# Attention of a vision tower on one core: values placed straight behind the next pair's scores, and odd heads' probability copies ahead of exponentials

## The edit

On TensorE, at each even head but 0, the values of the pair before move from behind the head's projection and turn to straight behind the scores. On ScalarE, at each odd head but 5, the copy of the turned probabilities moves ahead of the exponentials. Nothing is added or taken out.

```diff
 # TensorE, image()
                         scores(b, hd // 2 + 1)
                     elif hd == HEADS - 2 and not last:
                         scores(b + 1, 0)
+                    if hd and hd % 2 == 0:
+                        values(b, hd // 2 - 1)
                     if hd < 2 * AHEAD:
                         (project_k if hd % 2 else project_q)(b, AHEAD + hd // 2)
...
                         project_v(1, 1, 6)
-                    if hd and hd % 2 == 0:
-                        values(b, hd // 2 - 1)
                     if hd < 2 and not first:
 # ScalarE, image()
                         (copy_q if hd % 2 else copy_k)(b + 1, (hd - 2 * AHEAD - 1) // 2)
+                    if hd % 2 and hd != 2 * AHEAD - 1:
+                        copy_probs(b, hd)
                     if 0 < hd < HEADS - 2:
                         exps(b, hd + 2)
...
                         copy_x(b + 1)
-                    if hd:
+                    if hd and (hd % 2 == 0 or hd == 2 * AHEAD - 1):
                         copy_probs(b, hd)
```

## The program it belongs to

```python
h = tok(x)                                        # (4, 256, 192)
qkv = layernorm(h) @ W_qkv.T                      # 3 x 12 heads x 64
q, k, v = heads(qkv)
logits = jnp.einsum('bhtd,bhsd->bhts', q, k) / SCALE
att = jax.nn.softmax(logits, axis=-1)
o = jnp.einsum('bhts,bhsd->bhtd', att, v)
h = h + cat(o) @ W_out.T
h = h + ffn(layernorm(h))
```

## The kernel as it stood

| quantity | value |
|---|---|
| median of 3 runs (range) | 432.47 us (429.43 to 432.66) |
| profiled execution, its own time | 432.91 us |
| its span in the trace | 430.7 us |
| PE busy | 380.6 us (88%) |
| VectorE (DVE) busy | 243.0 us (56%) |
| ScalarE (ACT) busy | 173.6 us (40%) |
| GpSimd (POOL) busy | 146.6 us (34%) |
| granted TensorE clock, mean | 0.952 |
| PE's share of the chain that ended last | 73% |
| 142 to 176 us, in attention: PE / DVE / ACT busy | 32.83 / 23.82 / 25.03 us of 34.00 |

### One profiled run, no edit

How to read it: one execution, slowest core, us unless ns; L and a number is a source line. 1 busy time by engine, 2 the same in 40 slices (tenths; PEclk the granted TensorE clock), 3 DMA queues, 4 the chain that set the end, 5 groups by cost and what they waited for, 6 DMA issues and landing times.

```text
span 430.7 us, 6957 instructions
## 1 busy us (share of the span) xinstructions
PE 380.6 (88%) x2390; PEld 312.6 (73%) x2390; DVE 243.0 (56%) x679; ACT 173.6 (40%) x462; POOL 146.6 (34%) x129
## 2 busy tenths in 40 slices
PE   0697896999999999997999788768999999999985
PEld 0443665867877877875787556767899899899884
DVE  2500556886686587578457699612374564664520
ACT  1152234787678488668245311002232232232221
POOL 7777083002463142000030034230534534435124
PEclk9998569899999999999889899997999999999999
DMA  7960000002355000000000011139248358253022
GB/s 188 360 238 6 1 1 2 1 2 75 101 221 189 0 0 0 1 2 0 2 0 2 0 49 51 48 104 329 82 101 252 100 159 249 84 177 78 3 22 23
DMA packets 14825, 35.54 MB, mean 83 GB/s; under 512 B 3728, under 2 KB 10368, under 8 KB 13520
## 3 DMA queue, kind: packets, MB, share of 16 engines
q1 hardware_dynamic: 8656, 24.73, 17.2%
q0 software_dynamic: 6144, 10.48, 9.9%
HBM read 27.48 MB, written 7.75 MB: 82 GB/s over the span
## 4 chain that ended last, share of the span: by engine, by line
PE 73%; DVE 11%; ACT 6%; issue 4%; DMA 3%; SPq 2%; POOL 1%; ACTq 0%; POOLq 0%; DVEq 0%
PE bank L905 11%; PE bank L496 8%; PE bank L500 5%; PE bank L497 5%; PE bank L499 5%; PE bank L498 5%; PE bank L674 5%; PE bank L658 4%; PE bank L646 4%; PE bank L759 4%; PE bank L547 2%; PE bank L833 2%; DVE cmp L1483 2%; DMA trash_no<-in_trash_no 1%; ACT prob L1010 1%
## 5 line engine op out<-in xcount | busy, mean ns | idle before, releaser
L1090 ACT ACTIVATE gate<-bank 128x320 f32<-128x320 f32 (+1 forms) x60 | 28.2, 470 | 79.6 <-PE bank L500 79.5
L1400 DVE TENSOR_TENSOR he<-gate,bank 128x320 f32<-128x320 f32 x48 | 23.4, 488 | 61.4 <-ACT gate L1090 61.4
L905 PE MATMUL bank<-w2e,he 128*128 128x192 f32 (+1 forms) x288 | 50.0, 330 | 2.0 <-issue 1.1
L461 POOL DMA_INDIRECT out_tokens<-ye,wn x24 | 36.6, 1525 | 38.6 <-ACT ye L1121 30.1
L905 PEld LDWEIGHTS bank<-w2e,he 128*128 128x128 f32 (+1 forms) x288 | 43.5, 172 | 6.9 <-issue 4.9
L1010 ACT ACTIVATE prob<-bank,negmax 128x256 f32<-128x256 f32 x96 | 44.5, 472 | 7.9 <-DVE negmax L1271 7.9
L1271 DVE TENSOR_REDUCE negmax<-bank 128x2 f32<-128x512 f32 x48 | 33.0, 687 | 12.4 <-PE bank L646 12.1
L359 POOL DMA_INDIRECT g<-in_x,idx_s x32 | 31.4, 982 | 10.4 <-issue 9.4
L471 POOL TENSOR_SCALAR we<-raw 128x3072 fp32r<-128x3072 f32 x6 | 16.5, 2748 | 51.6 <-PE bank L500 45.1
L658 PE MATMUL bank<-ident,prob 128*128 128x128 f32 x192 | 30.3, 281 | 3.1 <-ACT prob_t L1019 3.0
L496 PE MATMUL bank<-xd_hi,we 128*128 128x320 f32 x96 | 31.0, 323 | 1.8 <-DVE xd_lo L1512 1.8
(11 more groups left out here) (226 smaller groups left out, 886.0 us busy)
## 6 DMA issues: line engine op xcount, KB each, us to landing
raw<-in_w SPq DMA_DIRECT2D x8, 1536.0 KB, 7.6
w2e<-in_w SPq DMA_DIRECT2D x6, 576.0 KB, 6.0
slots_in<-empty POOLq DMA_DIRECT2D x4, 645.0 KB, 4.0
xd<-slots_in SPq DMA_DIRECT2D x8, 258.0 KB, 5.0
raw<-in_w POOLq DMA_DIRECT2D x4, 384.0 KB, 3.5
w2e<-in_wqkv SPq DMA_DIRECT2D x1, 1152.0 KB, 7.7
wq_rest<-in_wqkv SPq DMA_DIRECT2D x1, 1152.0 KB, 10.3
w2e<-in_w POOLq DMA_DIRECT2D x2, 576.0 KB, 5.5
```

The costliest lines, as they stand in the source:

```text
L461: nc.gpsimd.indirect_dma_start(out=out, out_offset=bass.IndirectOffsetOnAxis(ap=wn[0:rows, par, s, 1:2].bitcast(I32), axis=0), in_=ye[0:ro ...
L905: t = mm(bank[0:rows, 2 + (3 * par + s) % 2, 0:D], he[:, m, s * P:s * P + rows], w2e[:, par, m], start=(m == 0), stop=(m == FM - 1))
```

## Forecast, written ahead of the run

Attention was taken as bound by TensorE's own list; 7 pairs losing 0.72 us each gave 5.0 us, the other terms about zero or roughly cancelling, for 437.5 us, between 431.5 and 442.0.

## Timing with the edit

New time over old: 1.0208, so slower.

| quantity | before | after |
|---|---|---|
| median (runs) | 431.07 us (4) | 440.7 us (4) |
| range | 429.43 to 432.66 us | 439.75 to 445.09 us |
| profiled execution, its own time | 432.91 us | 440.48 us |
| its span in the trace | 430.7 us | 438.3 us |
| granted TensorE clock, mean | 0.952 | 0.957 |

The changed kernel is slower: ratio 1.0208, 95% interval 1.0145 to 1.027. Whether it is slower by more than 2% the interval leaves open.

What follows compares the result with a forecast made beforehand.

Steps and rivals of the forecast that it cites:

- Bound: Attention: TensorE's own list bounds it, so only waits opened or closed there and costs of shape following shape count.
- Heads 2 and 8: Pairs where no V product fills the gap: moving values costs 1.01 us, regains 0.29; 7 x 0.72 = 5.0 us lost.
- the 1.96: Earliest start of the odd head's turn after the even head's, in us, set by ScalarE's copy behind two exponentials plus signal.
- Which way back is the longer: Between two turns: ScalarE's trip, 1.96 us, was called longer than projection to projection, 0.92 us.
- Heads 4 and 10: Pairs where the V product fills most of the gap but ScalarE's copies bunch up: counted as about zero.
- Fewer changes of shape: Scores and values back to back on TensorE save one shape change, 0.2 us, at the remaining pairs.
- ScalarE's lateness: At the remaining pairs, a loss from ScalarE being late, said to roughly cancel the 0.2 us shape saving.
- The other side: Strongest opposing case, attention: waits stay hidden, 20 pairs keep 0.19 us each, 3.8 us, giving 428.7 us; over 1% faster: 0.12.

## Review

### Why the prediction was right in direction and too low in size

The prediction was 437.5 us, between 431.5 and 442.0, with a loss of over 1% as the likeliest outcome (0.55); the changed kernel took 440.7 us. Some words first. Heads go in pairs, an even and an odd one. The scores of a pair are its Q times K, its values the turned (transposed) probabilities times V. For each head TensorE also projects Q or K of a later pair and turns the head's probabilities; at some heads it projects V too (a V product). Times from scores to scores are those from one pair's scores to the next pair's, and an inner image is the second or third of the four.

The main cause: the values of a pair used to run between an even head's turn and the odd head's projection, and covered two ways back to TensorE at once, the projection's (ScalarE's copy, then VectorE's) and the turned probabilities' (ScalarE's copy behind two exponentials). Moved ahead of the projection, they leave that gap empty. With only the values moved back, to between the projection and the turn, the kernel took 434.17 us against 440.7 with the change and 431 to 433 before; with ScalarE's half of the change alone it took 434.38, with TensorE's half alone 444.73. So TensorE's new order is the loss. In the traces 6.25 us of the 8.8 us that attention lost from scores to scores sit in that gap, at heads 2 and 8.

- **Bound.** The prediction said that TensorE's own list bounds attention and only its waits count. That held: an inner image grew from 35.49 to 38.03 us while TensorE's busy time in it went from 34.32 to 34.65.
- **Heads 2 and 8.** It counted 7 pairs at 0.72 us, 5.0 us. The mechanism is right, the term too small: from scores to scores these pairs lost 1.02 and 0.91 us in the inner images, 6.25 us over all seven. The step that was mis-sized is the odd head's turn after the wait. The sum left this turn as it was before, in a busy stream, where its four transposes took 0.44 us until the next work; out of an idle TensorE the next work started 0.63 us behind them. That is 0.19 us a pair. At head 2 the way from turn to turn was another 0.12 us longer (2.08 us): the 1.96 had been read at head 8, where ScalarE began its copy of the projection 0.03 us behind the projection's end, and at head 2 that was 0.17 us already before.
- **Which way back is the longer.** It named ScalarE's, at 1.96 us, and set the projection's trip of 0.92 us beside it as the shorter. ScalarE's did end last in the changed kernel, but the comparison was wrong in size: the odd turn also waits until the second projection itself has run, so the other way is 1.05 + 0.87 = 1.92 us. With the even heads' copies also put ahead of the exponentials the wait for the copy was gone at head 2, yet pairs 2 and 8 won back only 0.37 of about 1.0 us, and the kernel took 442.97 us.
- **Heads 4 and 10.** The prediction counted these as about zero, since the V product fills most of the gap. They lost 0.59 and 0.20 us in the first inner image, 2.3 us over all images: the largest miss. ScalarE's list is why. After head 4's projection it works without a break (timeline of ScalarE after: start us, us, line, operation):

```profile
161.65 0.39 ACT L994 ACTIVATE qs<-bank 128x256 fp32r<-128x256 f32 x1 [1.83 <-PE bank L500]
161.93 0.47 ACT L1010 ACTIVATE prob<-bank,negmax 128x256 f32<-128x256 f32 x1
...
162.83 0.61 ACT L1019 ACTIVATE prob_t<-bank 128x512 f32<-128x512 f32 x1
163.31 0.51 ACT L1004 ACTIVATE v<-bank 128x384 f32<-128x384 f32 x1
163.68 0.42 ACT L1023 ACTIVATE ot<-bank 128x256 f32<-128x256 f32 x1
163.94 0.42 ACT L994 ACTIVATE ks<-bank 128x256 fp32r<-128x256 f32 x1
...
165.10 0.66 ACT L986 ACTIVATE xt_hi<-bank 128x512 fp32r<-128x512 f32 x1
165.58 0.67 ACT L1019 ACTIVATE prob_t<-bank 128x512 f32<-128x512 f32 x1
```

  The first record's bracket shows ScalarE idle for 1.83 us until the projection is there, because the projection now comes behind the values; then everything that TensorE needs next is queued behind it. TensorE first stands at the turn of the next image's tokens (L611), which needs the copy of V at 163.31:

```profile
163.94 0.65 PE L611 MATMUL bank<-ident,xn 128*128 128x128 f32 x4 [0.55 <-ACT v L1004]
```

  This wait, which did not occur before, is head 4's loss; the last image has no such turn, and its head 4 lost 0.07 us. The copy at 165.58 then holds the values of head 6 for 0.44 us. ScalarE's work is the same and has moved later. At head 10 the next image's projection, behind a bunch of the same kind, waited 0.67 us instead of 0.50.
- **Fewer changes of shape.** The prediction let this gain cancel ScalarE's lateness. It is there where nothing else hides it: at head 6, 4.58 to 4.43 us, 0.15 an image in three images, with waits for ScalarE's copies that are nearly level (0.67 us before, 0.44 and 0.18 after).
- **The other side.** That every wait stays hidden and 20 pairs keep 0.19 us each did not happen; only head 6 in three images gained, 0.15 us each.

The sum in the two traces: heads 2 and 8 +6.25, heads 4 and 10 +2.30, head 6 +0.29 (three times -0.15, and +0.75 in the last image; unrounded starts), the steps between images -0.05, from the last scores to the next stage -0.27: +8.52 us for attention from image 0's third scores on. Ahead of it the change's run was 0.54 us shorter and behind it 0.38, which leaves the spans' 7.6. The medians differ by 9.6 us; against the median of 19 more runs of before, 432.97 us, the changed kernel is 7.7 us slower. Those runs went from 429.38 to 435.59, so the 2 us between the two differences lie within the spread of one kernel. That the time fell inside the range is owed in part to its width: the gap at heads 2 and 8 was foreseen, the loss at heads 4 and 10 was not.

### What to carry to other kernels

On an engine that works in order, an item that waits for nothing is worth most in the gap between two items that wait for each other: ask what it covers there before moving it. When a round trip is uncovered, add the work that must still run after it before comparing it with a second trip; trips that look far apart (1.05 and 1.96 us) can end level (1.92 and 1.96). And an engine that is not full can still be late: ScalarE was busy for 25.1 of the changed image's 38.0 us, and what counted was when its first input came.

### What the runs showed of the hardware

- Four transposes that follow each other took 0.44 us until the next work in a busy stream of their own shape, and 0.63 us after idle gaps of 0.18 and 0.67 us alike: the 0.18 us wait for a copy cost 0.37 us of TensorE's time.
- The granted clock varied near the end of attention. Before, TensorE was busy for 5.91 of 8 us (196 to 204 us) at a granted clock of 1.00, and then had 0.66 in the next 5 us, a mix of its two levels of 1.2 and 2.4 GHz; the changed kernel was busy for 11.69 of the 15.11 us from its last scores to the next stage and kept 1.00. The Trainium skill (TensorE: Matmul & The Clock Gate, Part 1) says that the low clock is the default and activity lifts it. The fall behind a stretch with idle time agrees; why the run with about as much idle time kept its clock stays open. The stretch from the last scores to the next stage took 15.38 us before and 15.11 after, so it is no part of the loss in these two traces. That it came out level is chance: TensorE stood idle there for 2.15 us before and 3.42 after, but before, at the low clock, eight matmuls of the values took 1.98 us, against 1.08 after.
